# Value groups interleaved, first maxima of the second head among them, the copy of x and the statistics of the next x at other places

## The edit

It does four things. The last two value groups (d = 4 and 5) run side by side, k by k, up to k = 3, and then one after the other, so that the tiles that the score operands lie over are read for the last time earlier. The second head's maxima 0 to 3 go among these steps, in the two PSUM places (`D(1)` and `D(2)`) that the first head's use in turn; only its tile 4 stays behind the first scores. The copy of the next x from the input to the state in DRAM is issued after the last value weights instead of ahead of the first pair, and the second head's code rows and score operands are loaded inside the first pair. The statistics of the next x, their four small groups of matmuls and its normalisation leave the last pair for the output projection, where the matmuls follow the steps k = 0 to 3 of m = 2; there the residual is loaded after the reciprocals instead of before.

```diff
...
 V_PLACE = (0, 1, 2, 3, 0, 3)
-FIRST_MAX = {(3, 4): 0, (3, 5): 1, (4, 0): 2, (4, 1): 3, (4, 2): 4, (4, 3): 5, (4, 4): 6, (4, 5): 7}
+
+FIRST_MAX = {(3, 4): (0, 0), (3, 5): (0, 1), (4, 0): (0, 2), (5, 0): (0, 3), (4, 1): (0, 4), (5, 1): (0, 5), (4, 2): (0, 6),
+             (5, 2): (0, 7), (5, 3): (1, 0), (4, 4): (1, 1), (4, 5): (1, 2), (5, 4): (1, 3)}
+V_ORDER = [(d, k) for d in range(4) for k in range(CT)] + [(d, k) for k in range(4) for d in (4, 5)] + [
+    (d, k) for d in (4, 5) for k in (4, 5)]
...
                 next_bias_rows(0, p, n, 2)
+                if first:
+
+                    sp.wait_ge(v_dead, CT * (lb + 1))
+                    sp.sem_inc(gate, 1)
+                    load_score_codes(1)
+                load_score_ops(1, p)
                 if not first:
-                    load_score_ops(1, p)
                     odd_sums(lb, p - 1, g - 1)
...
+                ahead = (lb + 1) % B
+                sp.dma_start(state[bass.ds(ahead, 1)], x[bass.ds(ahead, 1)]).then_inc(copied, 16)
+
...
+                sp.wait_ge(max_done, STEPS * (HEADS * lb + 1))
+                sp.sem_inc(gate, 1)
+                load_max_ops(0, 1)
+
                 for i in range(2):
...
                     sp.sem_inc(gate, 1)
-                sp.wait_ge(v_dead, CT * (lb + 1))
+                sp.wait_ge(v_dead, CT * lb + 4)
                 sp.sem_inc(gate, 1)
                 load_set(1, 0)
-                load_score_codes(1)
-                load_score_ops(1, 0)
-
-                sp.wait_ge(max_done, STEPS * (HEADS * lb + 1))
-                sp.sem_inc(gate, 1)
-                load_max_ops(0, 1)
-                ahead = (lb + 1) % B
-                sp.dma_start(state[bass.ds(ahead, 1)], x[bass.ds(ahead, 1)]).then_inc(copied, 16)
-
                 pair(lb, 0, first=True)
...
                 load_sums(lb, PAIRS - 1, g - 1)
-                sp.wait_ge(pv_done, STEPS * HEADS * (lb + 1) + PROBS)
-                sp.sem_inc(gate, 1)
-                sp.dma_start(resid, state[bass.ds(lb, 1)].rearrange("a (m p) s -> p (a m) s", p=P)).then_inc(resid_loaded, 16)
                 store_recips(lb, PAIRS - 1, g - 1)
                 load_recips(lb, PAIRS - 1, g - 1)
+                sp.wait_ge(pv_done, STEPS * HEADS * (lb + 1) + PROBS)
+                sp.sem_inc(gate, 1)
+                sp.dma_start(resid, state[bass.ds(lb, 1)].rearrange("a (m p) s -> p (a m) s", p=P)).then_inc(resid_loaded, 16)
                 following = (lb + 1) % (LAYERS * B) // B
...
-            def max_tile(e, g, n, j, first=False):
+            def max_tile(e, g, n, j, spare=False, start=False):
+
                 if j == 0:
                     pe.wait_ge(max_ops[e], 64 * (g + 1))
-                if first:
-                    if j >= 2:
-                        pe.wait_ge(max_taken, STEPS * n + j - 1)
-                else:
-                    pe.wait_ge(max_taken, STEPS * n + j)
-                    if j == 0:
-
-                        pe.wait_ge(row_ready, n)
-                dst = D(1) if first and j % 2 else D(2)
+                if not (start and j < 2):
+                    pe.wait_ge(max_taken, STEPS * n + j - (1 if spare else 0))
+                if j == 0 and not start:
+
+                    pe.wait_ge(row_ready, n)
+                dst = D(1) if spare and j % 2 else D(2)
                 for half in range(2):
...
                                 max_tile(h % 2, g + h // 2, 2 * g + h, (u - LATE) % STEPS)
-                    if last_pair and t >= 12:
-                        (group_sums, group_spread)[t % 2](lb + 1, (t - 12) // 2)
...
                 n0 = HEADS * lb
-                for j in range(CT, QKV_CHUNKS):
-                    pe.wait_ge(ws_ready, CHUNKS * lb + j + 3)
-                    for half in range(2):
-                        d = 2 * (j - CT) + half
-                        if d < 4:
-                            pe.wait_ge(lo_staged, NSTAGED * lb + STAGED.index(("k", (2, 3, 5, 4)[d])) + 1)
-                        else:
-                            pe.wait_ge(v_evac, CT * lb + (1 if d == 4 else 4))
-                        for k in range(CT):
-                            last = token_group(j % 2, half, k, D(V_PLACE[d]))
-                            if d == CT - 1:
-                                last.then_inc(v_dead, 1)
-                            elif k == CT - 1:
-                                last.then_inc(v_done, 1)
-                            if (d, k) in FIRST_MAX:
-                                if (d, k) == (3, 4):
-                                    pe.wait_ge(max_codes[0], 16 * (lb + 1))
-                                    pe.wait_ge(v_evac, CT * lb + 3)
-                                max_tile(0, PAIRS * lb, n0, FIRST_MAX[d, k], first=True)
-                            if (d, k) == (5, 1):
-                                max_row(n0)
+
+                for d, k in V_ORDER:
+                    j = CT + d // 2
+                    if d % 2 == 0 and k == 0:
+                        pe.wait_ge(ws_ready, CHUNKS * lb + j + 3)
+                    if k == 0 and d < 4:
+                        pe.wait_ge(lo_staged, NSTAGED * lb + STAGED.index(("k", (2, 3, 5, 4)[d])) + 1)
+                    elif k == 0:
+                        pe.wait_ge(v_evac, CT * lb + (1 if d == 4 else 4))
+                    last = token_group(j % 2, d % 2, k, D(V_PLACE[d]))
+                    if d == CT - 1:
+                        last.then_inc(v_dead, 1)
+                    elif k == CT - 1:
+                        last.then_inc(v_done, 1)
+                    if (d, k) in FIRST_MAX:
+                        h, tile = FIRST_MAX[d, k]
+                        if (h, tile) == (0, 0):
+                            pe.wait_ge(max_codes[0], 16 * (lb + 1))
+                            pe.wait_ge(v_evac, CT * lb + 3)
+                        if (h, tile) == (1, 0):
+                            pe.wait_ge(max_codes[1], 16 * (lb + 1))
+                        max_tile(h, PAIRS * lb, n0 + h, tile, spare=True, start=(h == 0))
+                    if (d, k) == (4, 3):
+                        max_row(n0)
...
                 for u in range(AHEAD):
+                    if u == 1:
+
+                        pe.wait_ge(max_taken, STEPS * (n0 + 1) + 4)
                     for part in range(2):
                         scores(0, PAIRS * lb, n0, u, None, part, guarded=False)
-                pe.wait_ge(max_codes[1], 16 * (lb + 1))
-                for j in range(STEPS - LATE):
-                    max_tile(1, PAIRS * lb, n0 + 1, j)
+                max_tile(1, PAIRS * lb, n0 + 1, 4)
                 pe.wait_ge(v_evac, CT * (lb + 1))
...
                         pe.wait_ge(ws_ready, CHUNKS * lb + QKV_CHUNKS + m // 2 + 3)
-                    if m == 2:
-
-                        pe.wait_ge(norm_dve, 7 * (lb + 2))
                     for k in range(CT - 1):
...
                             pe.wait_ge(al_ready, CT * lb + k + 1)
+                        if m == 2:
+
+                            if k == 0:
+                                pe.wait_ge(out_taken, 2 * HEADS * (lb + 1) + 2)
+                            if k < 4:
+                                (group_sums, group_spread)[k % 2](lb + 1, k // 2)
                         y_step(m, k)
...
                 for d in range(CT):
-                    if d == CT - 1:
+                    if d == CT - 2:
...
-            def max_take(e, n, j, first=False):
+            def max_take(e, n, j, spare=False):
                 dve.wait_ge(max_done, STEPS * n + j + 1)
-                dve.tensor_reduce(nmax[:, e, j:j + 1], D(1) if first and j % 2 else D(2), AX_X, ALU.max, negate=True).then_inc(max_taken, 1)
+                dve.tensor_reduce(nmax[:, e, j:j + 1], D(1) if spare and j % 2 else D(2), AX_X, ALU.max, negate=True).then_inc(max_taken, 1)
...
                         attn_low(lb, t // 2 - 4)
-                    if last_pair and t in (5, 6, 7, 9, 10, 11):
-                        c = (5, 6, 7, 9, 10, 11).index(t)
-                        if c == 0:
-                            dve.wait_ge(x_loaded, 16 * (lb + 1))
-                        x_stats(lb + 1, c)
-                    if last_pair and t == 11:
-                        x_aggregate(lb + 1)
-                    if last_pair and t >= 12:
-                        (means_in, deviations, variances_in, spread_in)[t - 12](lb + 1)
...
                     value_low(lb, d)
-                max_take(0, n0, 0, first=True)
-                max_take(0, n0, 1, first=True)
+                max_take(0, n0, 0, spare=True)
+                max_take(0, n0, 1, spare=True)
                 value_low(lb, 3)
                 for j in range(2, STEPS):
-                    max_take(0, n0, j, first=True)
+                    max_take(0, n0, j, spare=True)
                 max_all(0, n0)
+                row(0, PAIRS * lb, n0)
+                for j in range(3):
+                    max_take(1, n0 + 1, j, spare=True)
                 value_low(lb, 4)
```

(43 more changed lines are left out.)

## The program it belongs to

```python
def attention(x, Wqkv, Wproj, bproj, rel_pos_h, rel_pos_w):        # layer 1 adds a bias to qkv
    q, k, v = split_heads(x @ Wqkv)                                # (B * 12, 1024, 64) each
    rel_h = einsum("bhwc,hkc->bhwk", q_as_grid, rel(rel_pos_h))
    rel_w = einsum("bhwc,wkc->bhwk", q_as_grid, rel(rel_pos_w))
    scores = 64 ** -0.5 * q @ k.T + rel_h[..., :, None] + rel_w[..., None, :]
    return merge_heads(softmax(scores) @ v) @ Wproj + bproj

for layer in range(2):
    x = x + attention(group_norm(x, groups=32, eps=1e-5), *weights[layer])
```

## The kernel as it stood

| what | value |
|---|---|
| time, median of 3 runs | 4333.98 us (4333.78 to 4340.96) |
| profiled execution, own time | 4339.94 us |
| its span in the trace | 4338.2 us |
| PE (TensorE matmul) busy | 4117.8 us, 95% |
| DVE (VectorE) busy | 2737.6 us, 63% |
| ACT (ScalarE) busy | 2088.2 us, 48% |
| TensorE's granted clock, mean | 0.971 |

### One profiled run, no edit

The page is one execution under the profiler, slowest core; times in us unless marked ns, Lnnn a source line. Parts: engine busy times, 40 slices in busy tenths (PEclk is TensorE's granted clock), DMA queues, the critical chain, the costliest instruction groups (busy, mean ns, idle before and its releaser), DMA issues.

```text
span 4338.2 us, 59725 instructions
## 1 busy us (share of the span) xinstructions
PE 4117.8 (95%) x19504; PEld 3106.7 (72%) x19504; DVE 2737.6 (63%) x2717; ACT 2088.2 (48%) x2248; POOL 363.1 (8%) x119
## 2 busy tenths in 40 slices
PE   6989999899999999999999999999999999999998
PEld 5966689666886668866688666886668766687666
DVE  4368743787437874378643886538854488644885
ACT  2256622566226652266522665327643276423764
POOL 1100021000210002100111001100011000110001
PEclk9999999999999999999999999999999999999998
DMA  6466564665556655666456664566655566555664
GB/s 243 179 214 190 158 228 174 215 189 170 212 189 213 197 162 200 217 204 186 154 218 234 179 197 154 219 218 192 188 168 219 200 196 178 178 225 200 194 186 165
DMA packets 285124, 845.86 MB, mean 195 GB/s; under 512 B 50232, under 2 KB 128824, under 8 KB 263840
## 3 DMA queue, kind: packets, MB, share of 16 engines
q1 hardware_dynamic: 280240, 840.53, 59.2%
q10 hardware_dynamic: 4608, 1.58, 0.1%
HBM read 625.70 MB, written 235.14 MB: 198 GB/s over the span
## 4 chain that ended last, share of the span: by engine, by line
PE 70%; DMA 10%; DVE 7%; issue 6%; SPq 5%; ACT 1%; DVEq 0%; POOL 0%; ACTq 0%; POOLq 0%
PE ps L512 11%; PE ps L513 11%; PE ps L514 11%; DMA R<-r_scratch 7%; PE ps L546 6%; PE ps L585 5%; PE ps L586 5%; PE ps L591 5%; PE ps L570 5%; PE ps L572 5%; PE ps L667 4%; DVE R L939 3%; DMA recips_scratch<-rs 2%; SPq L314 2%; SPq L306 1%
## 5 line engine op out<-in xcount | busy, mean ns | idle before, releaser
L779 ACT ACTIVATE p<-ps 128x1024 f32<-128x1024 f32 x768 | 789.4, 1028 | 788.0 <-PE ps L572 787.2
L922 DVE TENSOR_REDUCE nmax<-ps 128x1 f32<-128x1024 f32 x768 | 937.7, 1221 | 325.7 <-PE ps L546 321.9
L939 DVE TENSOR_TENSOR R<-p,R 128x1024 fp32r<-128x1024 f32 x768 | 949.7, 1237 | 139.4 <-ACT R L782 132.0
L512 PE MATMUL ps<-R 128*128 128x512 f32 (+1 forms) x2880 | 1006.3, 349 | 21.9 <-DVE R L950 10.1
L513 PE MATMUL ps<-R 128*128 128x512 f32 (+1 forms) x2880 | 1001.6, 348 | 0.0
L514 PE MATMUL ps<-R 128*128 128x512 f32 (+1 forms) x2880 | 1001.1, 348 | 0.0
L782 ACT ACTIVATE R<-ps 128x1024 fp32r<-128x1024 f32 x768 | 785.9, 1023 | 0.0
L1147 POOL TENSOR_TENSOR R<-wraw,R 128x1536 fp32r<-128x1536 f32 x97 | 356.2, 3672 | 3739.7 <-ACT R L770 3737.8
L585 PE MATMUL ps<-R,V 128*65 128x512 f32 x1536 | 621.6, 405 | 1.9 <-ACT attn L770 1.9
L512 PEld LDWEIGHTS ps<-R 128*128 128x128 f32 x2880 | 547.0, 190 | 98.2 <-DVE R L950 12.3
L586 PE MATMUL ps<-R,V 128*64 128x512 f32 x1536 | 615.8, 401 | 0.0
(11 more groups left out here) (58 smaller groups left out, 2244.5 us busy)
## 6 DMA issues: line engine op xcount, KB each, us to landing
R<-q_scratch SPq DMA_DIRECT2D x96, 1024.0 KB, 6.8
R<-r_scratch SPq DMA_DIRECT2D x576, 128.0 KB, 5.8
wraw<-in_wqkv SPq DMA_DIRECT2D x74, 768.0 KB, 5.3
q_scratch<-R SPq DMA_DIRECT2D x48, 1024.0 KB, 4.6
k_scratch<-R SPq DMA_DIRECT2D x48, 1024.0 KB, 5.0
r_scratch<-R SPq DMA_DIRECT2D x48, 1024.0 KB, 5.5
R<-k_scratch SPq DMA_DIRECT2D x192, 256.0 KB, 4.3
R<-k_scratch SPq DMA_DIRECT2D x96, 512.0 KB, 6.0
```

Of the source, the lines that this page charges most:

```text
L512: pe.matmul(out, a[0], b[0], start=first, stop=False)
L779: act.activation(p32[:, u % 2, :], D(u % 2), ACT.Exp, scale=SCALE).then_inc(probs_ready, 1)
L922: dve.tensor_reduce(nmax[:, e, j:j + 1], D(1) if first and j % 2 else D(2), AX_X, ALU.max, negate=True).then_inc(max_taken, 1)
L939: dve.tensor_tensor(Pl[u % PROBS], p32[:, u % 2, :], Ph[u % PROBS], ALU.subtract).then_inc(lo_ready, 1)
```

## Forecast, written ahead of the run

The prediction took TensorE to bound the kernel. Its terms, 12 + 1 + 3 = 16 us a block, came to 128 us in all and 4206 us; it predicted 4208 us, range 4172 to 4262.

## On the chip

The kernel now needs 2.6% less time.

The changed kernel takes 4222.03 us (median of 4 runs, 4215.47 to 4231.75) against 4334.19 us before in the same comparison: a ratio of 0.9738, 95% interval 0.9715 to 0.976, 112 us less. The profiled execution took 4231.75 us, its span is 4230.0 us. TensorE is busy for 4068.8 us (before 4117.8) with the same 19504 matmuls, and its mean granted clock is 0.987 (before 0.971). So of the 108.2 us that the span lost, 59.2 us are idle time of TensorE and 49.0 us are matmuls that took less time.

A forecast was written before the change was run, and what follows sets the result against it.

The forecast's parts named there:

- the step between values and scores: From the values' end to the first pair's first maxima, once a block: 19.2 us less 6.9, about 12 us saved.
- the copy of x: Moving this copy out of a stretch with saturated DMA engines (share 1.05) may save 1 us more a block.
- the statistics: Last pair of each block: 4 us saved, less about 1 us for normalisations ahead of the projection's evictions, so 3 us.
- the wait of 2.86 us: Wait for the query sets at the values' end: should go, as the change frees the sets before the values end.
- about 1.5 us of waiting for the first exponentials and evictions behind the values: Waiting expected to remain between the values and the first pair, beside 3.6 us of work.
- 5.1: Time in us expected behind the values: 3.6 of work and about 1.5 of waiting for first exponentials and evictions.
- six steps of scores: Work counted between values and first pair, with six maxima tiles: 5.4 us at a pitch of 0.45 us.
- the forecast 1.8: Time in us that four maxima tiles put among the value steps were expected to add there.
- The wait of 3.74 us: Wait for the aggregated statistics in the last pair: claimed to go, while the small matmuls only move.
- should just keep up: Claim that with the reciprocals' load coming earlier, the statistics behind it on VectorE are just in time.
- the strongest way to the other side: Statistics behind late reciprocals cost TensorE 9.6 us more in the projection, score operands win nothing: about 4380 us; slower: chance 0.03.
- the late load: Reciprocals' load, last pair: said to be issued 9.6 us after their store because the residual lies between.

## Looking back

### Why the prediction was right, and where a term was not

I forecast 4208 us, range 4172 to 4262, as 12 us a block from the step between values and scores, 1 us from the copy of x, and 3 us from the statistics. It came to 4222 us, 112 us saved where 126 were forecast. The main cause is the one that was named: at two places in each of the 8 blocks TensorE waited for late operands, and most of that waiting is gone. Its waits for query sets and position rows, for the second head's maxima and for the statistics fell from 184 to 75 us in the program, and two new waits took back 47 us; 49 us more came from matmuls that took less time, with the mean granted clock at 0.987 in place of 0.971. With only the values, the maxima and the loads around them changed (the front) the kernel took 4269.4 us, with only the statistics and the residual moved (the tail) 4303.9 us, each against 4336.8 us: 67 and 33 us. That the total came so close is partly luck, since the front gave 3.8 us a block less than forecast and the statistics 1.8 us more.

- **The step from values to scores and the first pair: 9.2 us a block, not 13.** The mechanism held: the query sets land before the values end (the wait of 2.86 us ahead of the first score is gone), and the waits for the second head's maxima fell from 54.0 to 11.9 us in the program. The term that was mis-sized is "about 1.5 us of waiting for the first exponentials and evictions behind the values". I left out that TensorE waits for the second head's code rows, which are loaded from DRAM once a block, before it enters the first pair. They are issued no later than before (3.0 us behind the last value matmul, 4.5 us before the change), but in the kernel before the maxima and their waits covered the time until they landed; without these the wait stands bare. It is 36.2 us in the program, 4.5 us a block. With nothing altered but that TensorE waits where it first reads the rows, the kernel took 4185.3 us instead of 4222.0, 37 us less, and the stretch behind the values took 4.7 us where 5.1 were forecast: this is the missing term. (The "six steps of scores" of my sum are six rows of the trace, two to a step, so three steps; the twelve rows and their 5.4 us stand.) As built the rows are issued only when the last value step is done, so an earlier place in the queue alone could have won back at most the 3.0 us from there to their issue (an estimate from these times; it was not run). The values also grew by 2.8 us in place of the forecast 1.8, 0.6 us of it a wait of the group d = 5 for the eviction of d = 3.
- **How much of it are the maxima.** With the second head's maxima put back behind the scores the kernel took 4243.9 us: as built they are worth 3.1 us of the 9.2 by the traces, a size that the medians leave uncertain, and the other 6.1 us stay with the earlier query sets and the moved loads, which no run told apart. As built the early maxima are worth little because TensorE then waits for the code rows instead. With that wait moved they are worth more: 4185.3 us with the maxima among the values against 4243.9 us with them behind the scores, 59 us (55 by the ratios to the kernel before).
- **The copy of x: about 1 us a block forecast, not shown.** With the copy issued in the first pair the kernel took 4232.6 us, and the interval of its ratio holds that of the changed kernel and the forecast 1 us alike. The first pair became 2.4 us shorter. Before, TensorE waited 1.6 us there for position rows, and now it does not; with the copy put back 0.3 us of this wait return and the pair is 0.7 us longer in the trace. So by these traces most of the 2.4 us has another cause than the copy's place, and which of the earlier loads it is stays open.
- **The statistics: 4.8 us a block by the traces, 3 forecast.** The last pair lost 11.0 us and the projection's stretch gained 6.2. The wait of 3.74 us that I counted is only a part of the 11.0: the small matmuls and the low granted clock behind the wait (0.84 in the 21 us from there) left the last pair with it. In the projection the matmuls came back, and in five of seven blocks some of the low clock too (mean 0.975 in that stretch in place of 0.993). The net was right within 2 us.
- **That the statistics "should just keep up" held, and by the order of two loads.** In one block read closely TensorE waits 1.48 us for the group means. With the residual loaded ahead of the reciprocals again it waits 7.62 us, and the kernel took 4309.2 us: 87 us slower, which loses all that the tail had saved. So the late reciprocals, the first half of what I called the strongest way to the other side, were real and were kept off by the moved residual; by themselves they did not make the kernel slower than before (4309.2 against 4339.9 us). My reason for the late load was off in one point: the residual was not issued between the reciprocals' store and their load but 2.4 us ahead of the store, and it was the store that landed late.
- **Where the time went, counted on TensorE.** Of the 108 us that the span lost, 59 are idle time and 49 are the same 19504 matmuls in less time, at a higher granted clock. I had the clock in the sum for the front, since I took the whole stretch of 19.2 us with its clock of 0.69 rather than the waits in it.

### What to carry to other kernels

A wait that closes a gap need not be the only one there. When a change takes it away, list every wait that the engine passes before its next real work, with the time at which each operand is issued and what has covered it so far, and move each wait to the instruction that first reads the operand (here 37 us for one moved wait). Price a gap on TensorE by the whole stretch up to the next steady step: here a stretch of 19.3 us held 8.1 us of waits and 5.4 us of work at the full clock, and the rest was matmuls at a lower granted clock. A large transfer that nobody needs soon goes behind the small ones of a chain that someone waits for (here 87 us for the order of two loads).

### What the runs showed of the hardware

Several short waits went with a lower clock here, as one longer wait did. Before, a wait of 2.86 us and four of 1.3 us lay in one stretch with a granted clock of 0.69; with the maxima put back and the wait for the code rows gone, pairs of matmuls still went from 0.62 to 1.22 us, from the level of 2.4 GHz to that of 1.2, within three waits of 1.32 us. In the projection of the changed kernel the clock fell to half for 3.4 to 13.7 us in five of seven blocks, behind a wait of 0.9 to 1.7 us that stands among small matmuls; why it did not in the other two is open. The Trainium skill, "TensorE: Matmul & The Clock Gate", Part 1, section "What's actually happening", says that "the default state is throttled, and activity releases the throttle"; this trace agrees: the clock is 1.00 in the 15.5 us of values in which TensorE was busy for 15.38 and 0.91 in the 9 us with the wait of 4.19 us behind them.

A small transfer behind a large one in the same queue landed late: the reciprocals' store (8 KB) let the next load be issued after 1.7 us with nothing large ahead of it, after 7.9 and 9.6 us with the residual (3 MB) just ahead. In both of these cases the store landed 0.2 us behind the residual. The Trainium skill, "DMA: Bandwidth & Descriptors", section "Queues, rings and completion order", says that on each DMA engine the descriptors of a queue are consumed in ring order; the three numbers agree.
